# Another order of the engines' units: a two-layer sandwich kernel with four interleaved sequences

**Profile.** How to read it: one execution, slowest core, us unless ns; L and a number is a source line. 1 busy time by engine, 2 the same in 40 slices (tenths; PEclk the granted TensorE clock), 3 DMA queues, 4 the chain that set the end, 5 groups by cost and what they waited for, 6 DMA issues and landing times.

```text
span 1714.0 us, 32436 instructions
## 1 busy us (share of the span) xinstructions
PE 1411.4 (82%) x13044; PEld 848.6 (50%) x13044; DVE 1312.9 (77%) x2265; ACT 1229.1 (72%) x2367; POOL 360.1 (21%) x222
## 2 busy tenths in 40 slices
PE   3656887989879779789898888888779799998887
PEld 2112454446556444446655643344445465565654
DVE  5999989557777799889768787975895845777664
ACT  4633881898666678888887647789736787888876
POOL 2000000013252230114324300000320431545440
PEclk9678997999999899999999889999879999999999
DMA  6764243003230133231120404520430000101100
GB/s 229 248 242 131 99 104 74 1 13 74 65 63 8 29 96 124 88 124 23 38 61 17 95 17 136 175 100 0 115 64 14 19 15 10 23 13 33 23 20 19
DMA packets 70981, 121.71 MB, mean 71 GB/s; under 512 B 6864, under 2 KB 28112, under 8 KB 69072
## 3 DMA queue, kind: packets, MB, share of 16 engines
q1 hardware_dynamic: 70832, 119.65, 24.6%
HBM read 89.34 MB, written 15.60 MB: 61 GB/s over the span
## 4 chain that ended last, share of the span: by engine, by line
PE 31%; DVE 28%; ACT 25%; issue 12%; DMA 2%; POOL 1%; SPq 1%; DVEq 0%; ACTq 0%; POOLq 0%
ACT tiles L1593 9%; PE psum L602 5%; DVE neg_max L1197 5%; DVE tiles L1119 4%; ACT L1427 3%; PE psum L848 2%; DVE tiles L1113 2%; PE psum L880 2%; ACT tiles L1633 2%; ACT tiles L1537 2%; PE psum L881 2%; DVE ssq L1232 2%; DVE tiles L1123 2%; PE psum L972 2%; PE psum L980 2%
## 5 line engine op out<-in xcount | busy, mean ns | idle before, releaser
L1755 POOL TENSOR_TENSOR tiles<-tiles 128x1024 f32<-128x1024 f32 x64 | 153.3, 2395 | 851.4 <-DVE tiles L1378 851.4
L602 PE MATMUL psum<-cst,tiles 128*128 128x128 f32 x1408 | 213.6, 289 | 69.2 <-ACT tiles L1593 14.7
L602 PEld LDWEIGHTS psum<-cst,tiles 128*128 128x128 f32 x1408 | 165.1, 147 | 140.6 <-issue 69.2
L1197 DVE TENSOR_REDUCE neg_max<-psum 128x2 f32<-128x1024 f32 (+3 forms) x176 | 189.0, 1118 | 39.3 <-PE psum L800 38.7
L1593 ACT ACTIVATE tiles<-psum,lmax,invn 128x128 f32<-128x128 f32 x512 | 185.3, 477 | 21.7 <-DVE lmax L1247 16.7
L673 PE MATMUL psum<-tiles,cst 128*128 128x512 f32 x256 | 143.7, 691 | 37.5 <-DVE tiles L1123 37.5
L1766 POOL TENSOR_TENSOR tiles<-tiles,lsum 128x1024 f32<-128x1024 f32 x64 | 123.1, 1925 | 224.2 <-DVE lsum L1253 224.2
L1427 ACT ACT_TABLE_LOAD x125 | 160.4, 1283 | 2.9 <-PEq L1969 0.7
L1119 DVE TENSOR_TENSOR_SCAN tiles<-tiles 128x512 f32<-128x512 f32 x128 | 154.0, 1233 | 3.9 <-ACT tiles L1486 0.6
L1486 ACT ACTIVATE tiles<-tiles,colp 128x512 f32<-128x512 f32 x128 | 89.0, 718 | 73.6 <-DVE tiles L1119 60.5
L800 PE MATMUL psum<-bcst 64*128 64x128 bf16 x2048 | 138.8, 230 | 0.0
(11 more groups left out here) (226 smaller groups left out, 3292.8 us busy)
## 6 DMA issues: line engine op xcount, KB each, us to landing
tiles<-bc_scratch SPq DMA_DIRECT2D x128, 512.0 KB, 4.8
v_prev<-tiles SPq DMA_DIRECT2D x112, 128.0 KB, 2.3
split_scratch<-tiles SPq DMA_DIRECT2D x96, 128.0 KB, 2.4
tiles<-split_scratch SPq DMA_DIRECT2D x32, 384.0 KB
wts<-in_wts SPq DMA_DIRECT2D x1, 3114.0 KB, 16.1
tiles<-in_x SPq DMA_DIRECT2D x8, 256.0 KB, 3.1
out<-tiles SPq DMA_DIRECT2D x8, 256.0 KB, 2.4
tiles<-in_rowp SPq DMA_DIRECT2D x1, 768.0 KB, 7.4
```

Of the source, the lines that this page charges most:

```text
L602: ins = nc.tensor.transpose(ps[:, j * 128:(j + 1) * 128], src[:, j * 128:(j + 1) * 128], ident)
L1197: nc.vector.tensor_reduce(nm[:, j, :, i * n:(i + 1) * n], ps.rearrange("p (e n) -> p e n", e=2)[:, :, 0:n * keys].rearrange("p e (a n) -> ...
L1755: tt(T(TURNED, 2), T(TURNED, 2), T(TURNED + 2, 2), ALU.add).then_inc(sem("qk_sum"), 1)
```

**Old kernel.**

| | before |
|---|---|
| time, median of 3 runs | 1711.48 us (1704.70 to 1712.75) |
| the profiled execution's own time | 1715.73 us |
| its span in the trace | 1714.0 us |
| TensorE (matmul) busy | 1411.4 us, 82% |
| VectorE busy | 1312.9 us, 77% |
| ScalarE busy | 1229.1 us, 72% |
| GpSimd busy | 360.1 us, 21% |
| mean granted clock of TensorE | 0.931 |

**Task.**

```python
# layer 0, mixer: RMS norm, state-space scan (16 states), gated attention in chunks of 256
v = silu(xn @ v_w.T + v_b);  mx = silu(s6(xn, ...))
u, zr, hx = split(mx @ mx_w.T + mx_b);  u = sigmoid(u);  z, r = split(silu(zr))
attn = softmax(q k^T / sqrt(128) + bias + causal)
h = silu(hx + (attn @ v) * r @ h_w.T + h_b);  x = x + u * (h - x)
# layer 0, feed-forward
x = x + (silu(x @ wg.T) * (x @ wu.T)) @ wd.T
# layer 1, attention with 16 heads of 8, causal, over 512 keys
x = x + softmax(scores) @ V @ Wo.T + bo
# layer 1, feed-forward: twice (DEPTH = 2)
q, k, v = split(shift_token(x) @ wqkv);  q, k = rotary(l2norm(q) * qs, l2norm(k) * ks)
attn = softmax(where(mask, -max, 8 * q k^T))     # 8 heads, windows of 64: each row sees a band of keys
x = x + (attn @ v) @ wo
a, g = split(layernorm(shift_token(x)) @ w1 + b1);  x = x + (a * gelu(g)) @ w2 + b2
```

**Change tried.** Only the tables ORDER (all five engines) and BANKS are replaced; units, instructions, tiles and sizes are as before. The new order was made with two things counted otherwise: the unit `l_exp` of the banded softmax (eight activations of 128x128) with its full length, and ScalarE may be kept for a unit of the loaded table while one of another table is ready. Read off the two ScalarE orders with the tables that the units name, the order before asks for 125 table loads and the new one for 93.

```diff
 ORDER = {
     "PE": (
-        "80010000010110200100210300380130030130210420030310520120200420300510610700600730430510820410900800920530630710a20610c10b"
+        "80010010110200010300100200380110430020010530120130220200430320300510610700600710830410920430500800910a20530610c10b10f10e"
...
     "DVE": (
-        "10000080280080510180710200100280310300380480180610410500400510610780980800600730020030130220120230310810910a10b20310c10d"
+        "10000080280080580710110200100280310380180680400310410510610700400580880920000600730020120230130210810910a10b30320310c10d"
...
     "ACT": (
-        "80080110000010110200200110300310410500400510600610710800700810910a10b00900a00b30020030230120220130310c10d30430510e10f203"
+        "80080110000010110200200110310410500310600400510710800610910a10b00700820000900a00b30020230130220110c10d10e10f30320300c304"
...
 BANKS = (
-    "012101020000101212122340454510440440001104514411041041041415210024202104206420606060604620420420640235635057075305305702"
+    "010101020001212312131340454400420444020420245002020245624060212410312462461235701605160513602467024024604260420424702450"
...
```

More of the change, by code:

```diff
@@ L196 @@
     "PE": (
-        "80010000010110200100210300380130030130210420030310520120200420300510610700600730430510820410900800920530630710a20610c10b"
-        "00a10f10e10d00c10g00b00f00e00d20710h00g10i30810j00h00i30900j10k20810l10n10p10m10o10q30a10r00k00l00n00p00m00o00q30c00r10s"
-        "30b10t10u10v10w20920a30f30e30d20c00s30g00t00u00v00w20b30h10y10x10z11011111211b11g11e11c11d11i11f11h11711911811411511311a"
-        "11600y00x00z01101001230i01b20f01g01e20e01d01c11j01f20d01i01h01711l11k11n01411m11o11q11p11s11r11w11t11v01830j11x11z12111u"
@@ L201 @@
[L201 to L236, removed]
-    "DVE": (
-        "10000080280080510180710200100280310300380480180610410500400510610780980800600730020030130220120230310810910a10b20310c10d"
[L239 to L249, removed]
-        "50f50g22c50h50i50j03y03z32e50k50l50m50n50o04022b50q50p04204150r50s50t04350u50v04404532f04650w50x04750y50z32g221510400512"
-        "40151151322332h21y22221x22440221z40322022d51432i51551632j32k32l40440551732m40640732n40840951840a40b40c32o32p40d40e40f40g"
-        "22e40h40i40j51951a40k22f51b40l40m40n40o40q40p22g40r51c51d40s51e40t40u40v22h40w32t32q22i32u32r22j40x51f22k51g51h22l40y32y"
-        "40z32v32s22m32z32w41022n51i41222o22p51j41133341332x33033433151k22t22q22u41433522r51l41522y33641633222s22z22v51m41722w337"
-        "33823323451n51o23051p41851q23141922x41a33923541b23633c33a33b23241c41d33d41e51s33e51r23723833f33g51t41f23941g33k33l23c23a"
-        "23b41h33h23d33i23e33p33q41i51u41j51v41k33m23f23g33n33u33j33v41l52541m52851w23k33r23l41p41n41o33s33o23h41q23p33w23i33t23q"
-        "33x52a52752623m23n23u23v33y23r33z23j23s23o41s41r23w41t41v23x23t41u42542a34042842634241w34134342742942c34434542b346421423"
-        "34741y41z42441x42042270042d70170252923y52c70323z52b52152251y52370470552424024224170670724370870970a70b24424570c70d70e70f"
-        "24651z51x70g42e70h70i70j24770k70l42f70m70n52052d70o60070q60160270p70r60370s70t70u70v70w70x60460542g70y60660770z710712711"
-        "71360860960a60b60c60d60e60f60g60h60i60j52e60k60l60m60n71471560o60q60p60r71660s60t60u60v42h71760w60x60y60z52f718610612611"
-        "61371971a61461542i61652g61771b42j61871c71d42k71e52h42l61961a52i61b42m61c61d71f71g71h61e52j71i52k52l42n71j52m61f61g61h71k"
-        "71l42o61i52n61j71m42p61k61l61m52o52p71n71o61n61o61p61q71p42t52t71q42q52q42u42r52r52u42y42z52y42v61s52v61r61t61v61u61w625"
-        "62a62762662862962c62b62162362261y61x61z62462062d42w52w71s71r52z71t71v71u71w62e72542s72a62f72872662g72742x72c62h72972b721"
-        "62i52s71y62j72372262k62l72062m72471x71z62n43372d53343462o62p43053052x53443153162t62q62u62r72e62y62v62z62w62s633630634631"
-        "62x72f63563263643572g43663763853572h43253663963c63a63b63d72i63e43753272j43872k63f63g72l53743972m53843c72n63k63h63l63i72o"
-        "72p43b43a63p63q63m53963j43d63n63u63v43e72t63r72q63o72u63s72r53c53b53a43f63w43g53d63x63t72y72v53e72z72w63y72s63z43k43l640"
-        "73373064273464164373164464572x64664773553f43h73673253g43i43p43q53k73753l73843m43u53h43n43v53i73953p43j43r53q73b73c43s53m"
-        "73a73d53n73e53u43w53v73f43x73g43o53r53j53s73k73h73l43t73i53w43y53o43z53x73p73q73m73j73n44073u73v73r73o53t73s44244144373w"
-        "44473x44573t53y44653z44773y54073z542541543740544545742546741743547744745746747"),
@@ L305 @@
-    "POOL": (
-        "80180010000010110230010410510310710810610a10b10910c00100220000400500310d10e00700800610g10h10f00a00b00910j10k10i00c10m10n"
-        "10l10o00d00e00g00h00f00j00k00i00m00n00l00o30130230430530330730830620120230a30b30920420520330c20720820650020a20b20920c30d"
-        "30e30g30h30f30j30k20d30i20e30m30n40020g20h30l20f20j30o20k20i20m20n20l20o401700402600501502404405403504505503407408406506"
-        "50750840a40b60160250a40950b50960460560360760860660a60b60960c40c50c60d60e60g60h60f70170260j60k60i60m60n70460l70570340d40e"
-        "60o70770870640g40h70a70b70970c50d50e40f40j40k50g50h40i40m40n50f50j50k40l50i50m50n40o70d70e50l70g70h70f50o70j70k70i70m70n"
+        "80010010110200010300100200380110430020010530120130220200430320300510610700600710830410920430500800910a20530610c10b10f10e"
@@ new lines @@
+        "10d20610g30710h10i00a10j00c00b20700f00e00d30800g20800h10k00i10l10p10n00j10m10q10o30910r30a20900k10s00l10t00p10v00n10u10w"
+        "00m00q00o30c00r30b20c30f30e30d20a20b30g20f20e20d00s10y10x00t10z11000u00v11211100w11b11g11e11d11c11f11i11h119113115114117"
+        "11a11611811j00y00x00z01001211k11l11n01101b11m11o11q11s11v11p11w11r11t01g01e11x11z12111u11y12312612712012212401d01c12812a"
+        "12c12512912e12i12h12b12d12f01i01f12j12l12n12g12k12p01h12m12o01912q01301512r01701a01401601820g12s30h12t30i01j30j20h20i12u"
@@ new lines @@
+        "01k01l20j01n12v01m01o12w01q01p13501s01r01v01w01t12x01x01z02101u01y02312y02602002202702413402502902802a02c02b02e02i02d02h"
+        "02f12z13602g02k02j02l13702n02p02m02o13d13113002q13802r13213e13302s02t13f13g13m13a13913h02u13b13n02v13c02w03513o13p13i13j"
+        "13q30k02x13k02y03430l13l02z30p13r13s30n30m13t30q30o13u03613v03703d13w30r03003103803203e03303f13x03g20k03m14214303903a13y"
+        "13z14014103h03o14403p03b14503n03c14603i03j03q30s14714g30t03k20l20p20n03l14814914f03r03s14a03t30v03u30u30w03v20m20q14h20o"
@@ new lines @@
+        "14i14o14b14c03w14j14d14p14e03x20r14q14r14x04204314l14k03y03z04004114s14z04415014m04514y14n30y04604714u14t15114v04g14w20s"
+        "30x30z04831004904f20t04a15315220v20u15420w31231115504h15604i04o04c04b15704d04e04j04p04q31b15804r04x31g31i31d15b15c04k04l"
+        "15915a15d15e04s15f04z05004m04y04n31e31f31c31h04u04t05104v31904w31331531a31731405305231631805420y20x05520z21021205631j211"
+        "50005750121b21g05821d31k50231l05b05c05905a05d05e31n31m05f31o31q31s50331v31w31p31r31t21c21f31x31z32131u31y323326327320322"
@@ new lines @@
+        "32421e21i32832a32532932c32e32i32b32h32d32f21h40021932j32l40132n32g32k40232p50432m32o21332q21540332r50521432s50621a21732t"
+        "21621821j50721k21l21n40421m21o21q40521s21v21p21r21w21t50821u21y21x21z22122322022622222722450922822a22c22540622922e22i22b"
+        "22d40722h22f22j22l22n22g22k50a22p22m22o50c22q50b22r40822s50f50e50d22t40932u32v32w33540c40a40b40f32x50g32y33422u32z40e40d"
+        "22w22v23533650h33733d33133050i33840g50j22x22y33233333e23433f22z33g33m33a33940h23640i23123023723d23833h33o33p23233b23f233"
@@ new lines @@
+        "23g23m23923a23h33i33j33q33c40j23b33n23o23e23p23n33k23i23j23q33r33s33l23c23k50k23l50l50p50n23r23s33t23t33u23u33v23v50m33w"
+        "23w50q50o33x23x50r34234333y33z34034124224323y23z34424024134550s40k34624450t40l50v40p24540n34824634934f34a50u50w34724734g"
+        "24824g24940m24f34h34i34o24a34c34b40q34j34d24h34e24i34p24o40o34q40r24c24b34r34x34l34k24j34s24q24d24r24x24e34z50y35034m50x"
+        "24l24k34n34u34t24s24m24z40s25024n35134y50z40t40u40v24u24t25140w51024p34v24y51234w35335251151b51g35451d51i35551f51c35624v"
@@ new lines @@
+        "25325235724w51e51h51935851551351435b35c35935a35d35e40y40x35f40z41041225425541125641b41g25741d41e25841f41c25b25c25925a25d"
+        "25e41i41h41941341541a70025f70170241741441670341851a51751641j51870460041k60160270560341l41n51j70641m41o41q41s41p41v41r41w"
+        "41t70741u41y41x41z42170842342642042260442742451k51l42860542a42c42542942e42i70942b42d51m42h42f51o70a42g42k51n51q51s51p606"
+        "51v51w42j51r51t60742l42n51u42p42m42o51y42q70c70b42r51x70f70e60870d51z52142s42t60970g52352052252652460a52752552952852a52c"
@@ new lines @@
+        "60b60c70h52e52b70i52i52h52d70j42u52f52j52l52g42w43560f60e60d52k52n60g52p52m52o42v52q52r60h52s70k60i70l70p60j70n70m70q70o"
+        "42x42y43470r42z52t60k60l60p60n60m60q60o43043160r70s43652u70t70u70w52v70v43743d60s43260t60u60w60v52x43852y53443343e52w52z"
+        "53543f43g43m43a43953653753d53153043h53843b43o43c43p60y60x43n53f60z61061243i43j61153g61b43k61g53261d43l61f53361c61e61i61h"
```

(120 more changed lines are left out.)

34 lines of the change are left out of this document (removed).

**Outcome.** Faster: a run takes 1.1% less time than it did.

The kernel after takes 1690.97 us (median of 4 runs, 1689.87 to 1693.33) beside 1712.12 us before (4 runs): a ratio of 0.9888, with a 95% interval of 0.9858 to 0.9918, so about 20 us less (14 to 24 us by the interval). The profiled execution took 1690.49 us, its span is 1688.5 us, and the mean granted clock of TensorE is 0.938 (0.931 before).

A forecast was written before the change was run, and what follows sets the result against it. No single engine was taken to bound the kernel; the chain passes between TensorE, VectorE and ScalarE. From 1711.5 us, 13 for loads and 11 for exponentials came off, giving 1687.5; predicted 1688 us, between 1655 and 1724 us.

The forecast's parts named there:

- Loads: Table loads on ScalarE: 93 instead of 125; by their share of the chain, 32 fewer save 13 us.
- Exponentials: Banded softmax's eight exponentials on ScalarE: ordering for their 2.90 us saves a sixth of VectorE's 67 us wait, 11 us.
- The other side: ScalarE's held SiLU and GELU groups come late, TensorE and VectorE run dry, about 1728 us; slower by over 0.5%: 0.22.

**Why the prediction was right in its sum and wrong in its terms.**

The main cause of the 20 us is that the new order loses less time to the length of the banded softmax's exponentials, a ScalarE unit of 2.90 us. In the order before, VectorE often had nothing to do between the maximum that those exponentials need and the sum over them, and waited 67.4 us in all, and TensorE waited 41.2 us for them; the new order puts other units there, and the waits are 34.9 and 18.7 us. That their length is the cause was shown by making the eight exponentials one instruction, 1.02 us instead of 2.90 us, in both orders: the order before then gains 57.2 us, to 1653.9 us, the new one 15.5 us, to 1675.5 us. So the exponentials' true length costs 41.7 us less in the new order, and with a short unit the new order is the slower one, by 21.6 us. The two together are the result, 41.7 - 21.6 = 20.1 us; that is the same four times split in two, not a further check. How the 41.7 us divide among VectorE's wait, TensorE's and ScalarE's own later units is not shown.

The time forecast, 1688 us in a range of 1655 to 1724, met the measured 1691 us, and so did the direction. The terms behind it did not hold:

- Loads. The forecast took the chain's share of the table loads, 2.9% or 50 us for 125, as the price of a load (0.4 us), and so 13 us for 32. Taking 32 loads out of the order before, with every unit in its place, gave 3.8 us (ratio 0.9977, 0.9965 to 0.9988), 0.12 us each; all 122 that can go gave 14.6 us, again 0.12 us each. The mechanism was right, the size three times too large. The Trainium skill ("ScalarE: Activation LUTs", "Table sets: the hidden batching unit") says to batch activations by set; the runs agree that fewer switches are better, but 41 us less work on ScalarE gave 3.8.
- In the new order all 90 loads together are worth 4.0 us, against 14.6 us for the 122 before. Part of that difference of 10.6 us is their number, 3.8 us. The rest, some 7 us, is about as large as the noise of these times; if it is real, it goes with where the loads stand or with what else moved. These 10.6 us and the 41.7 us of the exponentials overlap and can't be added.
- Exponentials. The forecast named VectorE's wait of 67 us and put a sixth of it, 11 us, on the path. This is the term that was most mis-sized: its measured counterpart is the 41.7 us. It also named too few waits: TensorE's 41.2 us were left out, and the chain before goes on from the exponentials to VectorE's sum only 12 times of 56, to TensorE 22 times and to ScalarE's own next unit 22 times.
- The other side. That the rest of the order is shuffled too was named and counted as zero. In the split above it costs: with the short unit the new order is 21.6 us slower although it has 32 loads fewer. Whether holding ScalarE for its table does this, or the other moves, or the new PSUM banks, was not tried.

So one term was 9 us too large and another some 30 us too small, and a loss of about 25 us (21.6 and the 3.8 us that the fewer loads give) was left out. They made up for each other: that the forecast met the time within 3 us is luck. That the wait on ScalarE counts, and not its total work, is seen from two runs of the order before: with the loads taken out its busy time fell by 154 us (1229.1 to 1075.3) and the time by 14.6 us; with the short exponentials its busy time fell by 113 us (to 1115.9) and the time by 57.2 us.

The chain of waits was a poor scale for single lines in a kernel with four interleaved sequences: it put 50 us on loads that were worth 14.6 us. For the exponentials it put 158 us, although an order can't remove them, only waits for them.

**What to carry to other kernels.**

In a fixed order over several engines, find the pairs of units on one engine that enclose a unit of another, and count what stands between them; then sum what every engine waits for that unit, not one engine alone. Here VectorE's and TensorE's waits for it fell by 58.9 and 36.3 us with the short unit, and the time by 57.2 us in one order; in the other they fell by 32.5 and 17.9 us, and the time by 15.5 us. Make an order with the measured length of each unit, above all of a unit that is many small instructions: of these two orders, each is the faster one for another length of the same unit. Price a cost by taking it away in place, not by its share of the chain of waits, which was three times too large for the loads here.

**What the runs showed of the hardware.**

A table load keeps ScalarE for hardly more than its own 1283 ns: in this stretch of the kernel before the next activation begins 10 to 20 ns after the load's end.

```profile
1109.78 1.28 ACT L1427 ACT_TABLE_LOAD   x1
1111.08 1.33 ACT L1486 ACTIVATE tiles<-tiles,colp 128x512 f32<-128x512 f32 x2
1112.43 1.28 ACT L1427 ACT_TABLE_LOAD   x1
1113.72 0.60 ACT L1667 ACTIVATE tiles<-psum 128x512 f32<-128x512 f32 x1
```

The Trainium skill ("ScalarE: Activation LUTs", "What ACT_TABLE_LOAD costs") gives the same 1283 ns, and with a drain of about 1380 ns some 2.66 us for a switch. No such drain shows here: from the start of one load to the start of the next, with two activations between, is 2.65 us. The measurement decides: 1.3 us a switch, from the end of the activation ahead of the load to the start of the one behind it.

Eight activations of 128x128 in a row, each with a scale and bias column of its own, take 2.90 us, one of 128x1024 without them 1.02 us, for as many elements: the small ones begin (2.90 - 0.478) / 7 = 0.35 us apart, each shown with 478 ns, so some 130 ns of each overlap.
